# Splitting the layer norms tile by tile and reordering evictions, scan and gelus in a one-core graph and state-space tower

### What does this kernel compute?

```python
def _layernorm(x, axis=-1, eps=1e-05):
    m = jnp.mean(x, axis=axis, keepdims=True)
    v = jnp.var(x, axis=axis, keepdims=True)
    return (x - m) / jnp.sqrt(v + eps)

def _ssm_layer(h, A, B, C, D):                       # four layers
    Cbar = C.mean(0)
    def step(state, u):
        y = jnp.einsum('bnh,n->bh', state, Cbar) + u @ D.T
        new_state = jnp.einsum('nm,bmh->bnh', A, state) + (u @ B.T)[:, :, None]
        return (new_state, y)
    _, ys = jax.lax.scan(step, state0, jnp.swapaxes(h, 0, 1))
    y = jnp.swapaxes(ys, 0, 1)
    return _ln(jax.nn.gelu(y, approximate=False) + h)

h = tok(x)                                            # patches, three graph convolutions
a = _layernorm(h) @ Win.T + bin_
for l in range(4):
    a = _ssm_layer(a, A[l], B[l], C[l], D[l])
h = h + _ln(a) @ Wout.T + bout
h = h + ffn(_layernorm(h))                            # top half of the tokens, gelu MLP
```

### Which lines change?

The subtraction of the mean moves into the statistics loop: after tile k's statistics and a small sum, VectorE subtracts the mean of tile k-1 (`take_mean`). GpSimd's part of the norm is gone, so VectorE does all seven tiles. For most norms of the steps, sum and 1/sqrt stand in PSUM bank 6 and no longer in SBUF. The 1/sqrt takes two iterations where it took three. VectorE evicts the first three tiles between its multiplications, ScalarE the last four after its second and third gelu. The scan of the next step runs between half-tile gelus of tiles 5 and 6, and three `direct` units are issued inside the scan. Semaphores and small tiles are renamed to suit; the diff below is cut to its core.

```diff
+DVE_UC = 3
 ORDER = {(4, 1): (5, 0), (5, 0): (4, 1)}
-TURN = [0, 2, 4, 6, 7, 7, 7, 7]
-FEED = [0, 0, 0, 0, 4, 12, 20, LC]
+TURN = [0, 4, 4, 5, 7, 7, 7, 7]
+FEED = [0, 0, 0, 0, 6, 16, LC, LC]
 PROJECT = [0, 0, 0, 0, 2, 4, 6, 7]
-ACT_UC = 2
-DVE_N = 5
+EVICT = [DVE_UC, DVE_UC, DVE_UC + 2, 7, 7, 7, 7, 7]
...
-                        pe.wait_ge(uc_ready, n if k == ACT_UC and r > 1 else n - 1)
+                        pe.wait_ge(uc_ready, n if k in (0, DVE_UC) and r > 1 else n - 1)
...
             def advance(s):
-                for r in range(1, LEVELS + 1):
-                    scan(s, r)
-                    if s > 0 and r <= 2:
-                        direct(s, r - 1)
+                scan(s, 1)
+                if s > 0:
+                    direct(s - 1, NT - 1)
+                scan(s, 2)
+                scan(s, 3)
+                if s > 0:
+                    direct(s, 0)
+                scan(s, 4)
+                scan(s, 5)
+                if s > 0:
+                    direct(s, 1)
                 z_states(s)
                 z_tokens(s)
...
-                    if k >= 2 or s == 0:
+                    if (k >= 2 or s == 0) and (k + 1 < NT or last_step):
...
+            def outputs(s):
+                scan(s, LEVELS)
                 z_out(s)
                 z_tokens(s)
-            def gelu(s, k):
+            def gelu(s, k, b0=0, b1=8):
                 n = 2 * UNITS + s * NT + k
                 u = s * NT + k
                 act.wait_ge(tok_mm, n + 1)
                 if u >= 2:
                     act.wait_ge(gel_used, u - 1)
-                for b in range(8):
+                for b in range(b0, b1):
                     ins = nc.scalar.activation(GEL[:, n % 2, CH * b:CH * b + CH], PS[0:TT, n % 2, CH * b:CH * b + CH],
                                                ACT.Gelu, bias=ZT[:, s % 2, k, b:b + 1])
-                ins.then_inc(tok_ev, 1)
+                if b1 == 8:
+                    ins.then_inc(tok_ev, 1)
             act.wait_ge(zeroed, 3)
-            advance(0)
+            for r in range(LEVELS):
+                scan(0, r)
+            outputs(0)
             to_uc(0, 1)
             to_uc(1, 1)
             for s in range(STEPS):
                 act.wait_ge(zt_ev, s + 1)
-                for k in range(NT):
+                last_step = s + 1 == STEPS
+                for k in range(NT if last_step else NT - 2):
                     gelu(s, k)
-                    if k == 0 and s > 0:
-                        to_uc((s - 1) // 2 + 2, (s - 1) % 2, 0, ACT_UC)
-                if s + 1 < STEPS:
-                    advance(s + 1)
+                    if s > 0:
+                        to_uc((s - 1) // 2 + 2, (s - 1) % 2, EVICT[k], EVICT[k + 1])
+                if not last_step:
+                    for r in range(LEVELS):
+                        scan(s + 1, r)
+                        if r < 4:
+                            gelu(s, NT - 2 + r // 2, 4 * (r % 2), 4 * (r % 2) + 4)
+                    outputs(s + 1)
...
-            def norm(q, h, src):
-                place = ORDER.get((q, h), (q, h))
-                pool.wait_ge(mean_set, 2 * place[0] + place[1] + 1)
-                for k in range(DVE_N, NT):
-                    t = T[:, k, 8 * h:8 * h + 8, :]
-                    mean, rstd = (v[:, h, 8 * k:8 * k + 8].unsqueeze(2).broadcast_to([TT, 8, CH]) for v in (MEAN, RSTD))
-                    link(g_.tensor_tensor(t, src[:, k, 8 * h:8 * h + 8, :], mean, ALU.subtract))
-                    g_.tensor_tensor(t, t, rstd, ALU.mult).then_inc(t_ready_p, 1)
-
-
             for h in range(2):
-                norm(0, h, RES)
-                pool.wait_ge(t_ready, (h + 1) * DVE_N)
+                pool.wait_ge(off_mean, (h + 1) * NT)
...
-                norm(5, h, RES)
-                for k in (DVE_N - 1, NT - 1):
-                    normed(pool, 5, h, k)
+                normed(pool, 5, h, NT - 1)
...
-                norm(1 + l, h, T)
...
+            def rsqrt(v, y, t, link=link, out=None):
                 link(v_.tensor_scalar(t.bitcast(I32), v.bitcast(I32), 1, None, ALU.logical_shift_right))
                 link(v_.tensor_scalar(y.bitcast(I32), t.bitcast(I32), -1.0, float(0x5f3759df), ALU.mult, ALU.add))
-                for _ in range(3):
-                    link(v_.scalar_tensor_tensor(out=t, in0=y, scalar=-0.5, in1=y, op0=ALU.mult, op1=ALU.mult))
-                    link(v_.tensor_tensor(t, t, v, ALU.mult))
-                    link(v_.scalar_tensor_tensor(out=y, in0=t, scalar=1.5, in1=y, op0=ALU.add, op1=ALU.mult))
+                link(v_.scalar_tensor_tensor(out=t, in0=y, scalar=-0.1875, in1=y, op0=ALU.mult, op1=ALU.mult))
+                link(v_.tensor_tensor(t, t, v, ALU.mult))
+                link(v_.scalar_tensor_tensor(out=y, in0=t, scalar=0.5625, in1=y, op0=ALU.add, op1=ALU.mult))
+
+                link(v_.scalar_tensor_tensor(out=t, in0=y, scalar=64.0 / 9.0, in1=y, op0=ALU.mult, op1=ALU.mult))
+                link(v_.tensor_tensor(t, t, v, ALU.mult))
+                link(v_.scalar_tensor_tensor(out=t, in0=t, scalar=-10.0 / 3.0, in1=t, op0=ALU.add, op1=ALU.mult))
+                link(v_.scalar_tensor_tensor(out=y if out is None else out, in0=t, scalar=5.0, in1=y, op0=ALU.add, op1=ALU.mult))
...
-            def statistics(q, h, src, k, twice=False):
+            stats, sums = [0], [0]
+
+            def by_token(q, h, i):
+
+                if 1 <= q < NL or (q, h) == (NL, 0):
+                    return PS[0:TT, 6, 64 * i:64 * i + 56]
+                return NRM[:, h, i, :]
+
+            def take_mean(q, h, src, k):
+
+                dve.wait_ge(summed, sums[0])
+                total = by_token(q, h, 0)[:, 8 * k:8 * k + 8].unsqueeze(2).broadcast_to([TT, 8, CH])
+                v_.scalar_tensor_tensor(out=T[:, k, 8 * h:8 * h + 8, :], in0=total, scalar=-0.5, in1=src[:, k, 8 * h:8 * h + 8, :],
+                                        op0=ALU.mult, op1=ALU.add).then_inc(off_mean, 1)
+
+            def statistics(q, h, src, k):
+
                 if k == 0 and q > 0:
                     normed(dve, q - 1, h, NT - 1)
                 for b in range(8):
                     ins = v_.bn_stats(ST[:, h, 8 * k + b, :], src[:, k, 8 * h + b, :])
-                if k + 1 == NT:
-                    link(ins)
-
-            def deviations(h, u, twice):
-
-
-                me, mo, mean, rstd = ST[:, h, u, 1], ST[:, h, u, 4], MEAN[:, h, u], RSTD[:, h, u]
-                diff, var, tmp, total, square, eps_var = (LNS[:, i, u] for i in range(6))
+                ins.then_inc(stats_set, 1)
+                stats[0] += 1
+                if k > 0:
+                    take_mean(q, h, src, k - 1)
+                dve.wait_ge(stats_set, stats[0])
+                u = slice(8 * k, 8 * k + 8)
+                v_.tensor_tensor(by_token(q, h, 0)[:, u], ST[:, h, u, 1], ST[:, h, u, 4], ALU.add).then_inc(summed, 1)
+                sums[0] += 1
+
+            def deviations(q, h, twice):
+
+
+                me, mo, rstd = ST[:, h, :, 1], ST[:, h, :, 4], by_token(q, h, 1)
+                diff, tmp, total, square, eps_var = (LNS[:, i, :] for i in range(5))
                 v_.tensor_tensor(diff, me, mo, ALU.subtract)
-                v_.tensor_tensor(total, me, mo, ALU.add)
-                link(v_.tensor_tensor(tmp, ST[:, h, u, 2], ST[:, h, u, 5], ALU.add))
-                v_.tensor_scalar(mean, total, 0.5, None, ALU.mult)
+                link(v_.tensor_tensor(tmp, ST[:, h, :, 2], ST[:, h, :, 5], ALU.add))
                 v_.tensor_tensor(square, diff, diff, ALU.mult)
-                link(v_.tensor_scalar(tmp, tmp, 1.0 / CH, None, ALU.mult))
-                link(v_.scalar_tensor_tensor(out=var, in0=square, scalar=0.25, in1=tmp, op0=ALU.mult, op1=ALU.add))
-                link(v_.tensor_scalar(eps_var, var, EPS, None, ALU.add))
-                rsqrt(eps_var, rstd, tmp)
-                if twice:
-                    link(v_.tensor_tensor(tmp, rstd, rstd, ALU.mult))
-                    link(v_.tensor_tensor(tmp, tmp, var, ALU.mult))
-                    link(v_.tensor_scalar(eps_var, tmp, EPS, None, ALU.add))
+                link(v_.tensor_scalar(tmp, tmp, 1.0 / CH, EPS, ALU.mult, ALU.add))
+                link(v_.scalar_tensor_tensor(out=eps_var, in0=square, scalar=0.25, in1=tmp, op0=ALU.mult, op1=ALU.add))
+                if not twice:
+                    rsqrt(eps_var, total, tmp, link, rstd)
+                else:
+
                     rsqrt(eps_var, total, tmp)
-                    link(v_.tensor_tensor(rstd, rstd, total, ALU.mult))
-
-            def normalise(h, src, k0, k1):
-                mean, rstd = (v[:, h, :].rearrange("p (k b) -> p k b", b=8).unsqueeze(3).broadcast_to([TT, NT, 8, CH])
-                              for v in (MEAN, RSTD))
-                t = T[:, :, 8 * h:8 * h + 8, :]
-                for k in range(k0, k1 + 1):
-                    if k < k1:
-                        chain[0] += 1
```

(68 more changed lines are left out.)

### What does the profiler show before the change?

One profiled execution on the slowest core, in us unless ns is written; L12 is line 12 of the kernel. 1 busy time (PEld: TensorE's weight loads), 2 busy tenths in 40 slices (PEclk: granted clock), 3 DMA queues, 4 the chain that ended last, 5 costly groups with the idle time before them and its releaser, 6 DMA issues.

```text
span 733.5 us, 11494 instructions
## 1 busy us (share of the span) xinstructions
PE 579.3 (79%) x4289; PEld 474.4 (65%) x4289; DVE 487.5 (66%) x1477; ACT 264.7 (36%) x723; POOL 236.2 (32%) x191
## 2 busy tenths in 40 slices
PE   3799996898978596996867859687763778988986
PEld 3565665898977485875756738476653567857766
DVE  2356652564648769359797786868689987617676
ACT  2334320131211412474444535354532642523340
POOL 5000004000000603445354554437253640631145
PEclk9799998999999597796969778696957788999997
DMA  7863101400000000000020002000000000000017
GB/s 143 180 158 97 36 0 37 69 1 2 2 3 1 0 2 0 1 3 0 2 51 2 1 10 43 0 2 16 1 0 2 1 1 1 1 0 1 1 25 152
DMA packets 35527, 19.19 MB, mean 26 GB/s; under 512 B 33640, under 2 KB 33960, under 8 KB 35464
## 3 DMA queue, kind: packets, MB, share of 16 engines
q1 hardware_dynamic: 35176, 18.07, 11.3%
q0 software_dynamic: 288, 0.27, 0.6%
HBM read 11.45 MB, written 3.21 MB: 20 GB/s over the span
## 4 chain that ended last, share of the span: by engine, by line
PE 54%; DVE 33%; issue 4%; ACT 4%; DMA 2%; SPq 2%; POOL 1%; DVEq 0%; ACTq 0%
PE PS L598 10%; DVE BIG L1278 8%; DVE BIG L1281 6%; PE PS L590 6%; PE PS L572 6%; PE PS L798 5%; PE PS L670 5%; PE PS L643 5%; PE PS L499 4%; DVE POS L1246 4%; PE PS L509 4%; PE PS L788 3%; PE PS L490 2%; ACT XTB L918 2%; DMA XS<-in_x 2%
## 5 line engine op out<-in xcount | busy, mean ns | idle before, releaser
L643 PE MATMUL PS<-IDENT,BIG 112*128 112x112 f32 x392 | 79.1, 355 | 77.5 <-DVE BIG L1281 72.3
L643 PEld LDWEIGHTS PS<-IDENT,BIG 112*128 112x128 f32 x392 | 58.1, 193 | 95.0 <-DVE BIG L1281 86.0
L1246 DVE BATCH_NORM_STATS2 POS<-BIG 112x6 f32<-112x64 f32 x672 | 90.9, 211 | 41.3 <-POOL BIG L1096 40.3
L918 ACT ACTIVATE XTB<-PS,ZT 112x64 f32<-112x64 f32 x448 | 97.7, 334 | 50.1 <-PE PS L598 49.8
L1044 POOL TENSOR_TENSOR BIG<-BIG,MEAN 112x512 f32<-112x512 f32 x24 | 34.9, 1454 | 226.1 <-DVE LNS L1291 226.1
L1096 POOL TENSOR_TENSOR BIG<-BIG,XTB 112x512 f32<-112x512 f32 x56 | 75.7, 1353 | 91.7 <-ACT XTB L918 91.7
L874 ACT COPY UC<-PS 128x448 f32<-128x448 f32 x63 | 42.3, 687 | 86.6 <-PE PS L643 86.5
L598 PE MATMUL PS<-SWD,UC 128*112 128x128 f32 x448 | 69.2, 303 | 0.2 <-ACT XTB L918 0.2
L1278 DVE TENSOR_TENSOR BIG<-BIG,MEAN 112x512 f32<-112x512 f32 x60 | 68.5, 1158 | 0.0
L1281 DVE TENSOR_TENSOR BIG<-BIG,RSTD 112x512 f32<-112x512 f32 x60 | 65.3, 1104 | 0.0
L598 PEld LDWEIGHTS PS<-SWD,UC 128*112 128x112 f32 x448 | 59.9, 199 | 5.1 <-ACT XTB L918 0.4
(11 more groups left out here) (177 smaller groups left out, 873.3 us busy)
## 6 DMA issues: line engine op xcount, KB each, us to landing
XS<-in_x SPq DMA_DIRECT2D x16, 588.0 KB
XS<-R SPq DMA_DIRECT2D x8, 448.0 KB, 7.9
out<-BIG SPq DMA_DIRECT2D x14, 196.0 KB, 3.2
POS<-in_pos SPq DMA_DIRECT2D x1, 392.0 KB, 6.3
R<-in_L_ffn_w SPq DMA_DIRECT2D x4, 64.0 KB, 2.2
out<-BIG SPq DMA_DIRECT2D x2, 112.0 KB, 2.9
out<-BIG SPq DMA_DIRECT2D x2, 84.0 KB, 2.2
CM<-in_L_attn_Bm SPq DMA_DIRECT2D x2, 64.0 KB, 5.3
```

The lines of the kernel that those rows point to most:

```text
L643: last = nc.tensor.transpose(PS[:, b + n % 2, TT * g:TT * g + TT], T[:, k, 8 * h + 2 * g:8 * h + 2 * g + 2, :], IDENT[0:TT, 0:TT])
L918: ins = nc.scalar.activation(GEL[:, n % 2, CH * b:CH * b + CH], PS[0:TT, n % 2, CH * b:CH * b + CH], ACT.Gelu, bias=ZT[:, s % 2, k, b:b + 1])
L1246: ins = v_.bn_stats(ST[:, h, 8 * k + b, :], src[:, k, 8 * h + b, :])
```

### What were the times without the change?

| | us |
|---|---|
| median of 3 runs (range) | 735.88 (735.79 to 740.06) |
| profiled execution, its own time | 735.35 |
| span of the profiled execution | 733.5 |
| TensorE matmul busy | 579.3 (79%) |
| VectorE busy | 487.5 (66%) |
| ScalarE busy | 264.7 (36%) |
| GpSimd busy | 236.2 (32%) |
| chain that ended last: TensorE, VectorE | 54%, 33% of the span |

### What happened to the run time?

Slower: a run takes 2.1% more time than it did.

The changed kernel took 752.36 us (median of four runs, 747.40 to 755.72) against 735.84 us for the kernel before on the same chip. The ratio is 1.0209, 95% interval 1.0148 to 1.0271: slower by 2.1%, some 15 us. The forecast was 723 us with a range from 703 to 739.

The account below looks back on a forecast made before the run. Seven step boundaries of about 32.5 us, bounded by a loop over engines, held most of it. Savings of 5 us in the steps, 6 us in the last step and 2 us elsewhere gave 13 us: 723 us, between 703 and 739.

Parts of the forecast that it names:

- The step that failed: Norm in each step: a chain shorter by some five instructions of 0.2 us about pays for the last tile's subtraction.
- The first norms: Outside the steps and the last step: 2 us saved elsewhere, though the subtraction adds work where VectorE is the limit.
- The extra work for each tile: First and final norms: the subtraction with its sum adds some 0.9 us a tile where VectorE is the limit.
- The last step: Last step: 6 us off; statistics grow about 8 us, multiplications shrink from 11 to 4.5, double chain loses 2, earlier start.
- The late last gelu: Each step: the last gelu comes after four rounds of scan with half gelus, 5 us later than before.
- The norm's gain: Each step: normalising and eviction fall from 17.4 us to about 11 us, so 6 us a step are saved.
- one line (0.7 us a step): Each step: what is left of the norm's saving after the later gelu, about 0.7 us, 5 us in all.
- The strongest way to slower: Half gelus and matmuls lengthen the scan, steps grow 2 us, VectorE's extra work shows: 752 us; slower had 0.11.

### Why was the prediction wrong?

The main cause, outright: the new norms and evictions by themselves are a gain, but two things that came with them cost more. With only these two undone the kernel took 709.23 us, 4.2% or 31 us under the kernel before. The first is the scan between the gelus: with the old order of scan and gelus alone put back the changed kernel falls from 1.021 of the kernel before to 0.980 (about 30 us, with what GpSimd's additions cost in the steps). The second is that GpSimd's additions of b_out to the residual start at the last subtraction and run under the chain of the first norms, the small dependent instructions by which VectorE computes 1/sqrt(var). With these additions alone moved behind the products the kernel falls to 0.999 (about 16 us). 31 us gained and 46 us lost are the 15 us that were measured.

**The step that failed** is the price of VectorE's chain between the last addition of gelu and the first product. The prediction took it as unchanged: "The shorter chain (some five instructions of 0.2 us) about pays for the last tile's subtraction." It measured 7.7 us in a step instead of 5.5, and the chain of the first norm alone 10.2 us instead of the 4.3 us of before. Left alone, the chain was priced rightly: with GpSimd kept away by two waits it is 5.7 us in the four of six steps that have no other copy of GpSimd beside it. In the changed kernel GpSimd's additions ran at the same time, and each held one of its instructions for the rest of its own 1.2 to 1.3 us. In the kernel before this could not happen in a step, as GpSimd had two tiles of the norm to do ahead of its next additions and waited for the chain to do them (5.67 us idle ahead of its subtraction in one step). The change took that part of the norm away and with it the order, and the later gelus moved the chain to where the next additions are ready. With two waits on GpSimd that take these collisions away, and the scan still between the gelus, the kernel took 728.14 us, ratio 0.9895. The forecast was 723 us; this one omission is 23 us of the 29 us that it was off.

The trace before held a warning. The prediction itself counted that VectorE's large operations took 1.53 us beside GpSimd and 0.68 us alone. And in the last step, where GpSimd's additions did run under a chain, one small instruction was held:

```profile
575.09 8.66 POOL L1079 TENSOR_TENSOR BIG<-BIG 112x512 f32<-112x512 f32 x7 [3.64 <-DVE BIG L1281]
...
582.53 1.33 DVE L1256 TENSOR_TENSOR LNS<-POS 112x56 f32<-112x56 f32 x1
```

Instructions of this shape take 0.25 us alone.

**The first norms** were expected to give a little. Up to the first scan the trace lost 8.3 us, of which 3.5 us had arisen before the first norm. The extra work for each tile was seen: a tile of the first norm takes 2.4 us of VectorE where it took 1.75 us. It was the chain that was not. With the two waits the stretch from the first statistics to the second scan took 95.4 us, where it took 102.7 us before and 107.8 us in the changed kernel.

**The last step** was to give 6 us, nearly all by an earlier start of its final norm. That came later instead: its statistics began 56.2 us after the start of the last scan, where it was 53.8 us before. From there to its last product it took 28.3 us, where it was 27.9 us. From the start of the last scan to its end the kernel took 3.2 us longer, and even with the two waits on GpSimd 0.9 us longer than before, so this term did not come. That the sum without collisions still came near the forecast (10.8 us less than before in the traces from the first statistics on, 13 us forecast) is luck in part: the first norms gave 7.3 us and not some 2 us, and the last step nothing.

**The late last gelu** was seen, and sized rightly: 5 us later was forecast, 4.75 us measured. The norm's gain was nearly right: some 11 us of normalising and eviction were forecast, where one step showed 17 us; that step measured 11.3 us after, and the mean of six steps fell from 16.4 us to 11.4 us, so 5 us and not 6. As forecast, the one nearly ate the other. But the two were netted in one line (0.7 us a step). That hid that one part of the change was a plain loss: the scan between the gelus alone, put into the kernel before, costs 3 to 4% (760.63 us against 737.63, a step of 36.2 us instead of 32.7 us), and without it the rest takes a step to 29.3 us.

**The strongest way to slower** that the prediction named was a scan lengthened by half gelus and inserted matmuls, at 752 us. The time came out by luck, the reason did not: the scan up to its last copy took 8.9 us instead of 8.3 us, and a step grew by 0.7 us and not by 2.

**How VectorE is held.** The Trainium skill, page "SBUF — State Buffer", section "Who interferes with whom", states that VectorE and GpSimd share one pair of ports, that a VectorE instruction with two SBUF inputs contends with a GpSimd instruction that reads SBUF, that one such as tensor_scalar in a two-port mode contends with GpSimd too, and that the one that comes second is blocked until the first is done. The trace agrees for the first kind: in the first norm tensor_tensor of 56 elements in SBUF took 1.17 to 1.19 us beside an addition and 0.22 us alone. The tensor_scalar of the chain were held too, 1.16 to 1.27 us instead of 0.18 to 0.19 us; whether they ran in a two-port mode no run shows. The section also states that an instruction with at most one SBUF input, outside the two-port modes, does not contend. The products with one factor in PSUM agree: 0.68 us with and without GpSimd's additions, of which 14 in the trace with GpSimd's first additions of a step later began beside one. One product with its factor in SBUF, in a norm of the last step of the changed kernel, began beside an addition of GpSimd and took 2.58 us. So PSUM kept the large operations free, and the chain, left in SBUF, stood open.

What stays open: neither a chain that avoids the contention by its operands, nor GpSimd's copy for a later layer (`COPY XS<-R`, the Toeplitz copy) moved away from the last tile's sum, was tried. That copy still delays the first product by about 1.4 us in each of the two of six steps that have one.

### What carries over to other kernels?

When work is moved in time, price it beside what will run there, not beside what ran where it came from: a chain of small dependent VectorE instructions in SBUF is a bad place for GpSimd elementwise operations, as here each link paid for a whole one. One wait that sends GpSimd behind the chain lengthened nothing that the traces show here, where GpSimd is busy for 22% of the time. And where a change holds two parts of opposite sign, put a number on each alone: here a net forecast of zero in a step was a gain of over 3 us with one part left out.

### What was not expected of the hardware?

Against a run of seven GpSimd additions VectorE advanced one instruction for each addition: seven links of the chain took 1.16 to 1.27 us each, 8.5 us in all (244.68 to 253.2), with 0.2 us of work in each. And a far smaller instruction was held just as long, or longer: a sum of eight elements a partition, 0.17 us alone, took 2.44 us in one step, until both GpSimd's addition (1.26 us) and the Toeplitz copy that followed it at once (1.54 us) were done.
